# Attention scores of a recommender read from SBUF instead of from a DRAM copy when they are spread to all partitions

## The edit

The four DMAs take `score` in SBUF as their source, with a step of zero over 128 copies of the one row. The store to DRAM, its semaphore and SyncE's wait on it are gone. ScalarE now waits for the copies of the group before, and no longer for its store, before it writes `score` again.

```diff
-        score_dram = nc.dram_tensor("score_dram", [G, B], fp32, kind="Internal").ap()
 ...
             def spread_scores(g):
                 sp.wait_ge(score_ready, g + 1)
-                for j in range(G):
-                    count(sp, spread[j], 16 * g)
-                sp.dma_start(score_dram, score[:]).then_inc(score_stored, 16)
-                sp.wait_ge(score_stored, 16 * g + 16)
                 count(sp, su_ready, G * g - G)
                 for j in range(min(G, T - G * g)):
-                    sp.dma_start(score_all[:, g % 2, j, :], score_dram[j:j + 1, :].broadcast_to([P, B]))\
+                    sp.dma_start(score_all[:, g % 2, j, :], score[j:j + 1, None, :].broadcast_to([1, P, B]))\
                         .then_inc(spread[j], 16)
 ...
             def make_score(g):
 
                 act.wait_ge(att3_done, g + 1)
-                count(act, score_stored, 16 * g)
+                for j in range(G):
+                    count(act, spread[j], 16 * g)
                 nc.scalar.activation(score[:], ps_att[0:G, :], ACT.Sigmoid, bias=col(ATT_B3, G))\
                     .then_inc(score_ready, 1)
```

More of the change, by code:

```diff
@@ L190, in recommender @@
             sem, ("v1_ready", "n1_ready", "o1_ready", "p2_ready", "n2_ready", "o2_ready"))
-        score_ready, score_stored = map(sem, ("score_ready", "score_stored"))
+        score_ready = sem("score_ready")
         spread = [sem(f"spread{j}") for j in range(G)]
```

## The computation

```python
B, T, D, H = 512, 50, 128, 128
r_e = jax.vmap(lambda tab, ids: tab[ids], in_axes=(0, 1), out_axes=0)(recent_emb, recent_features)
_, hs = jax.lax.scan(gru_step, jnp.zeros((b, d)), r_e)
unit = jnp.concatenate([hs, cand_t, hs - cand_t, hs * cand_t], axis=-1)
a = _prelu(unit @ att_W1 + att_b1, att_a1)
a = _prelu(a @ att_W2 + att_b2, att_a2)
att = jax.nn.sigmoid(a @ att_W3 + att_b3)          # one score per step and user

def aug_step(h, xa):
    x, s = xa
    ...
    u = s * u
    h_new = (1 - u) * h + u * h_hat
h_final, _ = jax.lax.scan(aug_step, jnp.zeros((b, hdim)), (hs, att))
```

## Where the time went without the edit

| | before |
|---|---|
| time, median of 3 | 547.98 us |
| profiled execution, its own time | 547.34 us |
| its span in the trace | 545.5 us |
| mean granted TensorE clock | 0.991 of full speed |
| TensorE / VectorE busy | 523.2 / 470.7 us |
| ScalarE / GpSimd busy | 312.9 / 323.7 us |
| DMA traffic | 50.37 MB, 92 GB/s over the span |
| chain that ended last, by engine | PE 29%, DVE 28%, issue 15%, ACT 10%, DMA 8%, POOL 8% |

### Profiler output for the unedited kernel

How to read it: one execution, slowest core, us unless ns; L and a number is a source line. 1 busy time by engine, 2 the same in 40 slices (tenths; PEclk the granted TensorE clock), 3 DMA queues, 4 the chain that set the end, 5 groups by cost and what they waited for, 6 DMA issues and landing times.

```text
span 545.5 us, 7313 instructions
## 1 busy us (share of the span) xinstructions
PE 523.2 (96%) x2151; PEld 355.1 (65%) x2151; DVE 470.7 (86%) x782; ACT 312.9 (57%) x504; POOL 323.7 (59%) x315
## 2 busy tenths in 40 slices
PE   5889879999999999999999999999999999999987
PEld 2455556676776675776766666766667766756674
DVE  6579489899899899899899898998998998998565
ACT  1454355665665665666666566656655656654452
POOL 6777847566676575676676676676666763521000
PEclk9999979999999999999999999999999999999998
DMA  5422563365564553663752853854644745402100
GB/s 115 53 52 47 142 113 84 102 125 87 123 115 87 140 106 66 139 108 63 160 107 54 157 99 72 155 91 121 119 91 106 111 97 108 58 2 78 40 0 1
DMA packets 126626, 50.37 MB, mean 92 GB/s; under 512 B 94678, under 2 KB 116567, under 8 KB 126604
## 3 DMA queue, kind: packets, MB, share of 16 engines
q1 hardware_dynamic: 119948, 36.47, 29.2%
q0 software_dynamic: 6656, 13.64, 17.3%
HBM read 38.97 MB, written 11.12 MB: 92 GB/s over the span
## 4 chain that ended last, share of the span: by engine, by line
PE 29%; DVE 28%; issue 15%; ACT 10%; DMA 8%; POOL 8%; DVEq 0%; SPq 0%; ACTq 0%
POOL rows L356 7%; DMA score_all<-score_dram 5%; DVE ah L724 4%; DVE keep L711 4%; DVE ps_au L720 4%; ACT ah_hi L459 3%; ACT h_hi L494 3%; DVE h L682 3%; DVE n_pre L652 3%; DMA score_dram<-score 2%; PE ps_x L905 2%; ACT n L474 2%; DVE h_lo L699 2%; PE ps_au L778 1%; PE ps_au L777 1%
## 5 line engine op out<-in xcount | busy, mean ns | idle before, releaser
L356 POOL DMA_INDIRECT rows<-recent_emb,idx_now x200 | 198.4, 992 | 48.5 <-issue 38.9
L381 POOL TENSOR_TENSOR x_lo<-x_t,x_hi 128x512 fp32r<-128x512 f32 x42 | 54.3, 1294 | 71.2 <-ACT x_hi L423 71.2
L389 POOL TENSOR_TENSOR hc<-h,cand_t 128x512 f32<-128x512 f32 x45 | 58.8, 1307 | 50.9 <-DVE h_lo L699 49.6
L455 ACT ACTIVATE r<-ps_r,bias_r 128x512 f32<-128x512 f32 x50 | 34.4, 689 | 40.8 <-PE ps_r L873 33.5
L459 ACT ACTIVATE ah_hi<-ah 128x512 fp32r<-128x512 f32 x44 | 27.8, 632 | 49.9 <-DVE ah L724 49.9
L699 DVE TENSOR_TENSOR h_lo<-h,h_hi 128x512 fp32r<-128x512 f32 x50 | 34.6, 692 | 15.7 <-ACT h_hi L494 15.6
L494 ACT ACTIVATE h_hi<-h 128x512 fp32r<-128x512 f32 x50 | 31.6, 631 | 25.8 <-DVE h L682 25.6
L905 PE MATMUL ps_x<-rh,w 128*128 128x512 f32 x90 | 45.9, 592 | 0.0
L500 ACT ACTIVATE hhat<-ps_x,sm 128x512 f32<-128x512 f32 x45 | 31.1, 690 | 21.1 <-PE ps_x L905 20.5
L644 DVE SCALAR_TENSOR_TENSOR rhn<-ps_nh,sm,r 128x512 f32<-128x512 f32 x50 | 37.1, 743 | 6.9 <-PE ps_nh L841 4.9
L474 ACT ACTIVATE n<-n_pre,sm 128x512 f32<-128x512 f32 x50 | 36.1, 721 | 11.7 <-DVE n_pre L652 11.7
(11 more groups left out here) (242 smaller groups left out, 1415.9 us busy)
## 6 DMA issues: line engine op xcount, KB each, us to landing
score_all<-score_dram SPq DMA_DIRECT2D x50, 256.0 KB, 4.1
x_dram<-rows SPq DMA_DIRECT2D x42, 256.0 KB
x_square<-x_dram SPq DMA_DIRECT2D x168, 64.0 KB, 2.4
rows<-recent_emb,idx_now POOLq DMA_INDIRECT x200, 3.7
w<-weights SPq DMA_DIRECT2D x1, 512.0 KB, 4.1
w<-weights SPq DMA_DIRECT2D x1, 256.0 KB, 3.9
score_dram<-score SPq DMA_DIRECT2D x13, 8.0 KB
w<-weights SPq DMA_DIRECT2D x1, 192.0 KB, 2.9
```

The source lines that it names most:

```text
L356: nc.gpsimd.indirect_dma_start(rows[:, k % RING, c, :], None, recent_emb, bass.IndirectOffsetOnAxis(ap=idx_now[:, (k // AHEAD) % 2, k % AH ...
L381: nc.gpsimd.tensor_tensor(x_lo[:, k % 2, :], x_t[:, k % 2, :], x_hi[:, k % 2, :].bitcast(fp32), ALU.subtract).then_inc(x_lo_ready, 1)
L389: nc.gpsimd.tensor_tensor(hc[:, k % G, :], h[:, k % RING, :], cand_t[:], ALU.mult).then_inc(hc_ready, 1)
```

## A guess before measuring

The kernel was taken as bound by VectorE, TensorE and the chain through them, about 9.7 us a step. The forecast summed 548 + 300 (late x loads) + 12 (last groups) = 860 us, 8 times in 10 within 610 to 930.

## Timing with the edit

The kernel now needs 62.7% more time.

| | before | after |
|---|---|---|
| time, median | 547.81 us (4 runs, 547.17 to 548.4) | 891.21 us (4 runs, 889.36 to 892.1) |
| profiled execution, its own time | 547.34 us | 890.69 us |
| its span | 545.5 us | 888.8 us |
| mean granted TensorE clock | 0.991 | 0.813 |
| TensorE / VectorE busy | 523.2 / 470.7 us | 565.4 / 471.2 us |

The kernel takes 1.6265 times as long (95% interval 1.6231 to 1.6298), 343 us more. VectorE does the same work, and the DMA queues move the same bytes but for the small store that is gone.

What follows compares the result with a forecast made beforehand.

Steps and rivals of the forecast that it cites:

- The rate of one partition: Score copies from one SBUF partition: about what one DMA engine carries, 27 GB/s, so 9.8 us a copy, 39 us for four.
- The bounds set around the guess: Limits for a score copy: 4.1 us, as now, and 106 us if the read side were tied to 1/128 of 426 GB/s.
- The loads behind: x_square loads behind the copies on the same queue land 27.3 us late; eleven groups add 300 us.
- The last groups: Copies of the last two groups, in the closing steps, add about 12 us.
- The way to the other side: Many engines read one partition as fast as the DRAM row; about six waits lose 1.4 us: 543 us; faster 0.20.

## Afterwards

### Why the prediction came true, and where its terms were off

**The main cause.** All of a changed copy's 256 KB come out of one SBUF partition, at about 25 GB/s. The first copy of a group lands 11.7 us after its issue and each further one 10.6 us later; before, the four were in flight together and a copy landed 4.1 us after its issue. SyncE's queue also holds the x loads, and they wait behind the copies. With the same copies reading 128 partitions of SBUF the kernel took 543.3 us; with only the source put back to DRAM 557.1; as changed 891.2, against 547.8 before. Half the bytes in as many pieces took 671.1 us, so bytes count and not pieces. Reading 16 partitions gave about 100 GB/s and 554.8 us. Not shown is whether other bytes of the same partition would come as slowly as the same bytes read again.

**The rate of one partition.** The prediction had no row for it and took what one DMA engine carried in the fastest burst before, 27 GB/s, and so 9.8 us a copy. It measured 10.6. The number was close, but the reason given for it, that a partition carries what an engine carries, was a guess, and its closeness is luck as far as the rows go. The runs show a limit on the side that is read: 16 partitions gave four times the rate of one. The bounds set around the guess were not sound. A partition tied to 1/128 of 426 GB/s (3.3 GB/s) would need 79 us for a copy and not 106. The 4.1 us is the time to landing of copies that overlap, and not the time that each adds to a row of four.

**The loads behind.** The x loads stand behind the four copies in the same queue. The prediction put their landing at 42.0 us after the score, 27.3 us late, and took the group as longer by just that: 11 x 27.3 = 300 us. In the stretch read, x was used 43.3 us after the score against 14.7 before, 28.6 us late. From the transpose to the next score took 25.1 us (468.88 - 443.80) against 23.9 (296.56 - 272.65), with the granted clock at 0.50 at first. Over all eleven groups, the starts of ScalarE's first and twelfth score show what was added, first before and then after:

```profile
56.84 0.68 ACT L437 ACTIVATE score<-ps_att,sm 4x512 f32<-4x512 f32 x1 [0.68 <-PE ps_att L832]
490.96 0.67 ACT L437 ACTIVATE score<-ps_att,sm 4x512 f32<-4x512 f32 x1
...
56.93 0.68 ACT L433 ACTIVATE score<-ps_att,sm 4x512 f32<-4x512 f32 x1 [0.69 <-PE ps_att L828]
809.14 0.67 ACT L433 ACTIVATE score<-ps_att,sm 4x512 f32<-4x512 f32 x1
850.88 0.68 ACT L433 ACTIVATE score<-ps_att,sm 4x512 f32<-4x512 f32 x1 [17.32 <-DMA score_all<-score]
```

They took 434.1 us before and 752.2 after: 318 us more, 28.9 a group, where the prediction had 300.

**The copies' own lateness.** The prediction counted the 27.3 us as late x loads alone. In the stretch of the trace that was read, a group's delay is some 9 us of waits for the first two score copies (6.54 + 2.47) and then 19.15 us for x. The sum is what was forecast; the split was not in it. With the x traffic taken out of the queue, the late copies alone cost 133 us, and the x loads behind them add 210.

**The last groups.** The prediction had 12 us for two groups in the closing steps. From the twelfth score to the end the kernel took 79.7 us (888.8 - 809.14) against 54.5 (545.5 - 490.96), 25 us more. This term measured twice its size, and with the 318 in place of 300 it makes up the 31 us by which the 860 came out too low. Not in it: ScalarE may write the last scores only when the copies of the group before have landed, and waits 17.3 us for that, in the last line above.

**The way to the other side.** The prediction's 543 us, if many engines could read one partition as fast as a DRAM row, was not worked out: six waits shorter by 1.4 us each would be 8.4 us, more than the 7.4 us that VectorE waited in all. The kernel with 128 source partitions took 543.3 us, 5.7 less than the kernel before measured beside it, so there was little to gain. With the changed access form and waits but a DRAM source it took 8 us more than before.

### What to carry to other kernels

A DMA that repeated one SBUF row to all partitions was limited by what came out of that one partition: 256 KB took 10.6 us of the queue, where four copies of rows in DRAM overlapped and each landed after some 4 us. Before a round trip through DRAM is removed, look from how many partitions the new source is read. Then look at what else is in that queue: here 210 of 343 us came from loads that merely stood behind the slow copies.

### What the runs showed of the hardware that was not expected

- SyncE's issue itself stalls when the queue is slow. In the changed kernel the first two copies of a group took 0.48 and 0.60 us to issue, the next two 6.74 and 10.38. Chain of waits, from 399 us on:

```profile
400.53 0.48 SPq L297
...
401.05 0.60 SPq L297
...
401.70 6.74 SPq L297
...
408.48 10.38 SPq L297
```

The four x_square loads behind them took 21.25 us to issue, against 2.14 before. A store that SyncE should issue later is thereby late as well.

- GpSimd's gathers go through another queue, which the profile counts on the same 16 engines: those issued in 402 to 440 us had a median of 19.8 us to landing, against 3.7 over the kernel before.
- The same DRAM row read 128 times was no bottleneck at that rate: four such copies in flight moved up to 426 GB/s.
- With the changed access form (one partition, 128 repeats of step zero, 512 elements), the moved waits and a DRAM source, an issue took 601 ns in place of 424, in a run that was 1.5% slower. With 128 source partitions it took 600 ns too, in a run that was not slower.
